# The first fold ahead of nine gathers, and x0_t by matmuls with 39 columns of the identity

**Trace summary.** The page is one execution under the profiler, slowest core; times in us unless marked ns, Lnnn a source line. Parts: engine busy times, 40 slices in busy tenths (PEclk is TensorE's granted clock), DMA queues, the critical chain, the costliest instruction groups (busy, mean ns, idle before and its releaser), DMA issues.

```text
span 1310.1 us, 22953 instructions
## 1 busy us (share of the span) xinstructions
PE 1259.9 (96%) x6371; PEld 1030.4 (79%) x6371; DVE 1007.0 (77%) x2968; ACT 938.0 (72%) x3078; POOL 944.0 (72%) x978
## 2 busy tenths in 40 slices
PE   2599999999999999999999999999999999999999
PEld 1477878887888888888888878888788888888778
DVE  2088999768886788967897588967889678876873
ACT  3076888668886778867886688866788678875883
POOL 7777989757886788857897578967888445552562
PEclk9799999999999999999999999999999999999999
DMA  6146666645655466646656455654666366554350
GB/s 238 34 102 131 121 146 140 131 86 122 135 128 105 87 139 140 137 81 121 134 124 133 93 116 129 130 117 86 141 139 135 72 125 131 124 126 104 63 108 7
DMA packets 107420, 152.65 MB, mean 117 GB/s; under 512 B 57640, under 2 KB 63024, under 8 KB 107036
## 3 DMA queue, kind: packets, MB, share of 16 engines
q0 software_dynamic: 28128, 85.16, 35.4%
q1 hardware_dynamic: 78852, 65.55, 18.9%
q10 hardware_dynamic: 312, 0.48, 0.1%
HBM read 10.22 MB, written 0.00 MB: 8 GB/s over the span
## 4 chain that ended last, share of the span: by engine, by line
PE 87%; POOL 6%; ACT 4%; issue 2%; DMA 1%; DVE 0%; DVEq 0%
PE part L801 21%; PE part L805 20%; PE part L802 20%; POOL gathered L341 6%; PE ps_top L824 5%; PE ps_x L781 4%; PE ps_x L784 4%; PE ps_x L782 4%; PE ps_misc L815 3%; ACT terms L517 2%; PE ps_top L836 2%; ACT pair_sums L495 1%; PE ps_top L901 1%; PE ps_misc L769 1%; DMA terms<-terms 1%
## 5 line engine op out<-in xcount | busy, mean ns | idle before, releaser
L517 ACT ACTIVATE terms<-part,x_t 128x128 f32<-128x128 f32 x2560 | 702.2, 408 | 279.7 <-PE part L805 274.6
L684 DVE SCALAR_TENSOR_TENSOR terms<-part,x_t,terms 128x128 f32<-128x128 f32 x2304 | 643.3, 343 | 140.4 <-PE part L805 130.7
L801 PE MATMUL part<-w_hi,x_hi 128*128 128x512 f32 (+1 forms) x1280 | 510.2, 399 | 3.6 <-ACT terms L517 2.7
L805 PE MATMUL part<-w_hi,x_lo 128*128 128x512 f32 (+1 forms) x1280 | 498.2, 389 | 0.0
L802 PE MATMUL part<-w_lo,x_hi 128*128 128x512 f32 (+1 forms) x1280 | 497.8, 389 | 0.0
L341 POOL DMA_INDIRECT gathered<-in_tbl,ids x312 | 354.8, 1137 | 72.6 <-issue 60.7
L801 PEld LDWEIGHTS part<-w_hi,x_hi 128*128 128x128 f32 x1280 | 241.0, 188 | 65.3 <-DVE terms L684 12.2
L805 PEld LDWEIGHTS part<-w_hi,x_lo 128*128 128x128 f32 x1280 | 240.8, 188 | 51.3 <-DVE x_lo L652 0.3
L802 PEld LDWEIGHTS part<-w_lo,x_hi 128*128 128x128 f32 x1280 | 241.5, 189 | 46.5
L362 POOL TENSOR_TENSOR terms<-terms 128x640 f32<-128x640 f32 x126 | 196.8, 1572 | 39.8 <-DVE prods L639 27.3
L639 DVE TENSOR_TENSOR prods<-x_shifted,x 117x512 f32<-117x512 f32 (+1 forms) x224 | 160.4, 716 | 9.4 <-DMA x_shifted<-x 9.1
(11 more groups left out here) (82 smaller groups left out, 875.2 us busy)
## 6 DMA issues: line engine op xcount, KB each, us to landing
terms<-terms POOLq DMA_DIRECT2D x126, 640.0 KB, 5.4
x_shifted<-x SPq DMA_DIRECT2D x634, 78.0 KB
gathered<-in_tbl,ids POOLq DMA_INDIRECT x312, 2.4
x<-x SPq DMA_DIRECT2D x62, 78.0 KB
x<-gathered SPq DMA_DIRECT2D x273, 8.0 KB
pair_sums<-in_w SPq DMA_DIRECT2D x1, 2496.0 KB, 10.3
w<-in_w SPq DMA_DIRECT2D x1, 2496.0 KB
wt<-in_wt SPq DMA_DIRECT2D x1, 768.0 KB
```

Source lines behind the costliest of these rows:

```text
L517: ins = act.activation(terms[p][q][:, unit(i), :], part[:, k * H:(k + 1) * H], ACT.Copy, scale=x0_t[n % 2][:, 2 * p + q, j:j + 1])
L684: dve.scalar_tensor_tensor(out=total, in0=parts[group_of(n, p, c, q) % PARTS][:, k * H:(k + 1) * H], scalar=x0_t[n % 2][:, 2 * p + q, j:j ...
L801: pe.matmul(out, hi, w1_hi[:, f, :], start=True, stop=False)
L805: pe.matmul(out, lo, w1_hi[:, f, :], start=False, stop=True).then_inc(s_part, 1)
```

**Old kernel.**

| what | before |
|---|---|
| median of three executions | 1313.06 us (1312.8 to 1313.1) |
| profiled execution: time, span | 1311.94 us, 1310.1 us |
| granted TensorE clock, mean | 0.989 |
| TensorE busy, whole span | 1259.9 us (96%) |
| TensorE busy from 200 to 1270 us | 1066.77 of 1070 us |
| VectorE, ScalarE, GpSimd busy | 77%, 72%, 72% |
| chain that ended last: TensorE | 87% |
| ScalarE idle ahead of its first terms of block 1, ended by the folds' transfers | 1.32 and 3.48 us |

**Computes.**

```python
e = jnp.stack([tbl_f[ids[:, f]] for f in range(39)], axis=1)   # (1024, 39, 16)
X0 = Xi = e
for W, b in ((W0, b0), (W1, b1), (W2, b2)):                     # three layers, H = 128
    Wr = W.reshape(128, 39, Xi.shape[1])
    Xi = jnp.einsum('hjk,bjd,bkd->bhd', Wr, X0, Xi) + b[None, :, None]
    res.append(Xi.sum(axis=2))
h = jnp.concatenate(res + [dense_ctx], axis=1)                  # (1024, 400)
h = jnp.maximum(h @ W_top1 + b_top1, 0.0)
h = jnp.maximum(h @ W_top2 + b_top2, 0.0)
y = h @ W_top3
```

**Change tried.** The first block's fold is issued ahead of the last nine gathers of the second group instead of behind them. `turn_x0t` builds x0_t by four ordinary matmuls, whose stationary operand is the 117 x 128 tile of x0 and whose streamed operand is the first 39 columns of the identity, in place of four transposes with the identity's 117 columns; the results lie side by side in PSUM, 39 columns each, and ScalarE's copy reads them there. It copies the same 39 columns per tile as before.

```diff
@@ in the loop over blocks on GpSimd, n == 0
                 else:
                     gather(1, FETCH[BLOCKS - 2], s_gathered[1])
+                    fold(n, 0)
                     fetch(n, slice(0, None))
-                    fold(n, 0)
                 spread_blocks(n)
@@ store_x0t (ScalarE)
                 act.activation(x0_t[m % 2][:, :, 0:NF],
-                               ps_misc[:, 0:TILES * ROWS0].rearrange("p (i r) -> p i r", r=ROWS0)[:, :, 0:NF],
+                               ps_misc[:, 0:TILES * NF].rearrange("p (i r) -> p i r", r=NF),
                                ACT.Copy).then_inc(s_x0t, 1)
@@ turn_x0t (TensorE)
                 for i in range(TILES):
                     col = m % BLOCKS * COLS + i * P
-                    ins = pe.transpose(ps_misc[:, i * ROWS0:(i + 1) * ROWS0], x0[m // BLOCKS % 2][:, col:col + P],
-                                       ident[0:ROWS0, 0:ROWS0])
+                    ins = pe.matmul(ps_misc[:, i * NF:(i + 1) * NF], x0[m // BLOCKS % 2][:, col:col + P],
+                                    ident[0:ROWS0, 0:NF], start=True, stop=True)
                 ins.then_inc(s_turned, 1)
```

**After the run.** The edit cost 1.0% of the run time.

| what | before | after |
|---|---|---|
| median | 1313.00 us (1312.8 to 1313.1, 4 runs) | 1326.62 us (1324.53 to 1328.77, 4 runs) |
| ratio, 95% interval | | 1.0104 [1.0087, 1.0122] |
| profiled execution: time, span | 1311.94, 1310.1 us | 1325.82, 1324.0 us |
| granted TensorE clock, mean | 0.989 | 0.988 |

The kernel became 13.6 us slower. First the page's count of instructions and busy time of TensorE after, whole span.

The account below looks back on a forecast made before the run. The prediction took TensorE to bound the kernel, with hardly an idle moment from 120 us on. Its sum was 1313.1 - 2.7 (fold) + 14.0 (x0_t matmuls) = 1324.4 us; it predicted 1324 us, range 1311 to 1328.

Parts of the forecast that it names:

- Two instructions for one: In x0_t's turn, an f32 matmul is two instructions, each with its weight load: eight pairs per block instead of four.
- Short streams don't help: In x0_t's turn, 39 streamed columns need not help: the load of some 120 weight columns sets the pace.
- The size: x0_t's turn on TensorE: 0.40 us per block before, 0.85 after; 0.45 more, times 31 blocks, 14.0 us.
- The fold's 2.7 us: First block's folds, issued near 93.5 us, land before ScalarE asks for those tiles; TensorE's 2.69 us idle goes, once.

**Why the prediction was right, and where a term was off.**

**The main cause.** TensorE bounds this kernel, and making x0_t by ordinary f32 matmuls costs it about 0.46 us in every block. With the matmuls alone the kernel took 1326.0 us against 1312.8; with the fold alone, 1312.7.

**Two instructions for one: right.** The prediction read from the counts that an f32 matmul is issued as two load and matmul pairs, where a transpose is one, so eight pairs would replace four transposes in a block. After the change there are 256 matmuls and 256 loads where there were 128. With single-pass operands, which give one pair per tile, the kernel took 1314.1 us, and the loss per block fell from 0.459 to 0.022 us.

**Short streams don't help: right, on a ground that doesn't hold.** The prediction held that the load of some 120 weight columns sets the pace, since at the same low clock transposes with 32 streamed columns came no faster (0.198 us) than those with 117 (0.195). The clock was not the same. Of the kernel before, the stretch of each burst, with the granted clock third from the end:

```profile
53.96:57.29 3.33, 3.32 (x16) 3.21 (x16) 0.00 (x0) 0.38 (x1) 2.42 (x4) 0.98 0.06 5
57.80:58.84 1.04, 1.04 (x5) 1.02 (x6) 0.00 (x0) 0.00 (x0) 0.73 (x2) 0.50 0.06 3
```

The transposes with 32 columns had the higher of the two levels (2.4 GHz), where those with 117 came every 0.10 us; why they took twice that stays open. So these rows gave the step no support, and that it came true is luck as far as they go. The runs do show it: pairs with 39 columns and pairs with 117 both came every 0.11 us from the third on, and with 117 columns the kernel took 1326.5 us, the same within the intervals. That rules out the number of streamed columns. Whether it is the load itself or another fixed cost of a pair was not separated, since no run changed the width of the weights.

The Trainium skill, page "TensorE: Matmul & The Clock Gate", section "LDWEIGHTS (loading the stationary operand)", gives a load as its number of columns over 1.2, in ns, whatever the rows: an estimate of 107 ns for 128 columns. The traces are near it: 0.11 us from pair to pair, with 39 streamed columns and with 117. Transposes with loads of 128 columns, too, came every 0.10 us before the change, a little under it; those with 32 columns and 32 rows, every 0.198 us, are not near it, and no run shows whether their load is the reason.

**The size: right.** Predicted 0.45 us per block in 31 blocks, 14.0 us, where a block's turn (the stretch of TensorE that makes x0_t) takes 0.40 us before and 0.85 after; the 0.106 us per pair in it was an estimate that no row gave. The turns drift by 0.459 us per block, 14.2 us in 31. Over four blocks in a row the turn took 0.39 us on average before and 0.84 after.

**The fold's 2.7 us: the step that failed.** The prediction said that TensorE's wait of 2.69 us for ScalarE would go, that the saving would reach the end, and that the slip of the nine gathers would cost nothing, since their rows are wanted only in the next block. The wait did go. But the fold alone moved the time by -0.1 us (interval -1.4 to +0.9). With it TensorE turned x0 in block 3 2.9 us earlier than before; then 1.18 us came back as a wait near 162 us, 1.74 near 171 and 0.47 near 223, behind VectorE, which waited for shifted copies of x0. From 113 to 170 us VectorE waited 5.6 us for these copies, where it had waited 1.3.

SyncE's queue issues both these copies and the stores of the gathered rows, and it wanted the rows at once: before, it waited 1.4 us for them and began to store at 107.01 us. After the change the last of these gathers went out 3.6 us later and the stores began at 110.74, again behind a wait for the rows, of 0.2 us. Beside the fold's transfers the copies ahead of the stores took longer too: the two that end them went out at 108.97 in place of 104.08. Either would have held up the stores; the runs don't separate them. From 60 to 210 us SyncE had waited 4.9 us for VectorE; it waited 4.1 with the matmuls alone, 1.0 with the fold alone and 0.5 with both. Read so, the third block goes by a queue that had little slack, and TensorE's earlier start doesn't make its copies come earlier.

That the bytes of these stores alone do it was tried and fell: with an eighth of them the fold's place still made no difference to the time (1311.40 against 1311.43 us). The trace shows 0.62 us of SyncE per transfer whatever its size, and more while folds are in flight; that fewer transfers, or gathers that don't slip, would free the gain was not tried and stays open.

**Why the sum came close all the same.** 1324.4 us was forecast and 1326.6 measured. The fold's 2.7 us did not come: without that term the sum would have been 1327.1 us, 0.5 above the measured time, within the spread of 1324.5 to 1328.8 us. The forecast held because the term that failed is small beside the 14.0 us.

**What to carry to other kernels.**

Count the instructions that an operation becomes before counting its columns: on this TensorE without idle time, an f32 matmul paid for two load and matmul pairs however few columns it streamed, and a transpose for one. Before two bursts are compared, read the granted clock of each. An early wait that is taken away is worth something only if no queue behind it runs without slack; look at the waits of the queue that feeds the next blocks, before and after. What fills a queue can be the number of its transfers rather than their bytes.

**What was not expected of the hardware.**

On SyncE's queue, five stores of 128 rows of 64 bytes took 3.10 us and five stores of 16 such rows 3.08 us: about 0.62 us for each transfer, with an eighth of the bytes. The same five took 7.0 and 7.2 us when issued while two accumulating transfers of 640 KB were in flight.

Pairs of an f32 matmul came every 0.11 us with 39 streamed columns and with 117, although transposes with 117 columns, one pair each, already came every 0.10 us.

Sixteen transposes with 32 streamed columns and 32 rows came every 0.198 us at a granted clock of 0.98 (2.4 GHz level), twice the 0.10 us of those with 117 columns and 117 rows at full clock. No run here says why.
